# Packed constants, statistics instructions and early scores in a two-layer graph kernel

**Profile.** How to read it: one execution, slowest core, us unless ns; L and a number is a source line. 1 busy time by engine, 2 the same in 40 slices (tenths; PEclk the granted TensorE clock), 3 DMA queues, 4 the chain that set the end, 5 groups by cost and what they waited for, 6 DMA issues and landing times.

```text
span 1677.2 us, 19541 instructions
## 1 busy us (share of the span) xinstructions
PE 1507.6 (90%) x6845; PEld 1079.1 (64%) x6845; DVE 1235.7 (74%) x1403; ACT 1027.0 (61%) x947; POOL 2.1 (0%) x13
## 2 busy tenths in 40 slices
PE   1799999999999997259999999999999999999998
PEld 1455544444554444147778787877787887878887
DVE  4654135444444554899999999999999999999990
ACT  2232101111111112289999999999999999999994
POOL 0000000000000000000000000000000000000000
PEclk9899999999999999569999999999999999999999
DMA  7478688787877778115445554544455444444420
GB/s 256 154 254 296 240 313 310 305 308 308 310 305 295 281 292 314 65 49 178 160 157 167 179 180 163 172 159 156 156 175 175 156 157 175 174 156 159 173 68 10
DMA packets 111415, 338.04 MB, mean 202 GB/s; under 512 B 14480, under 2 KB 65296, under 8 KB 102160
## 3 DMA queue, kind: packets, MB, share of 16 engines
q1 hardware_dynamic: 79888, 312.36, 51.4%
q10 hardware_dynamic: 31488, 25.17, 4.6%
HBM read 321.77 MB, written 15.73 MB: 201 GB/s over the span
## 4 chain that ended last, share of the span: by engine, by line
PE 39%; DVE 28%; issue 28%; DMA 2%; ACT 1%; SPq 1%; DVEq 1%; ACTq 0%
PE psum L709 30%; DVE stage L1149 13%; DVE stage L1158 6%; DVE stage L1137 5%; PE psum L826 2%; PE psum L720 1%; DVE stage L1146 1%; DMA carry<-feats 1%; PE psum L686 1%; PE psum L817 1%; PE psum L735 1%; PE psum L744 1%; PE psum L738 1%; DVE fin L1184 1%; PE psum L695 1%
## 5 line engine op out<-in xcount | busy, mean ns | idle before, releaser
L826 PE MATMUL psum<-probT,feats 128*128 128x256 f32 x2304 | 559.6, 386 | 58.7 <-ACT probT L592 58.7
L826 PEld LDWEIGHTS psum<-probT,feats 128*128 128x128 f32 x2304 | 414.6, 190 | 132.1 <-ACT probT L592 85.6
L709 PE MATMUL psum<-ring_low,gated 128*128 128x512 f32 x864 | 381.8, 596 | 1.1 <-DVE gated L1011 1.1
L1158 DVE CUSTOM_DVE_ANT_0 stage<-stage,mask 128x3072 f32<-128x3072 f32 x96 | 322.4, 3358 | 18.0 <-DVE stage L1149 18.0
L817 PE MATMUL psum<-ident,stage 128*128 128x128 f32 x2304 | 300.4, 273 | 6.2 <-ACT stage L582 6.2
L592 ACT ACTIVATE probT<-psum 128x1024 f32<-128x1024 f32 x288 | 293.7, 1020 | 16.9 <-PE psum L817 16.9
L817 PEld LDWEIGHTS psum<-ident,stage 128*128 128x128 f32 x2304 | 267.2, 141 | 45.6 <-issue 12.5
L709 PEld LDWEIGHTS psum<-ring_low,gated 128*128 128x128 f32 x864 | 164.3, 191 | 194.3 <-issue 191.5
L582 ACT ACTIVATE stage<-stage,negmax 128x3072 f32<-128x3072 f32 x96 | 274.6, 2860 | 22.8 <-DVE negmax L1170 22.0
L572 ACT ACTIVATE mask<-stage,ones 128x3072 uint8<-128x3072 f32 x96 | 274.2, 2857 | 14.6 <-DMA stage<-in_adj_dram 13.2
L1137 DVE SCALAR_TENSOR_TENSOR stage<-r_row,s_col,stage 128x2048 f32<-128x2048 f32 x96 | 225.5, 2349 | 11.3 <-issue 5.9
(11 more groups left out here) (119 smaller groups left out, 827.4 us busy)
## 6 DMA issues: line engine op xcount, KB each, us to landing
ring_low<-in_adj_cols_dram SPq DMA_DIRECT2D x54, 2048.0 KB, 7.7
stage<-in_adj_dram SPq DMA_DIRECT2D x144, 768.0 KB, 5.6
ring_high<-in_adj_cols_dram SPq DMA_DIRECT2D x18, 2048.0 KB, 7.6
stage<-in_adj_dram SPq DMA_DIRECT2D x144, 256.0 KB, 3.1
scratch<-carry ACTq DMA_DIRECT2D x12, 768.0 KB, 8.1
carry<-scratch ACTq DMA_DIRECT2D x6, 1024.0 KB, 9.2
scratch<-in_x_dram SPq DMA_DIRECT2D x6, 512.0 KB, 6.4
carry<-feats ACTq DMA_DIRECT2D x6, 512.0 KB, 8.3
```

The lines of the kernel that those rows point to most:

```text
L709: mm = pe.matmul(acc0[g % 3], gated[:, c * CB + j, :], slot0[:, j, :], start=c == 0 and j == 0, stop=c == NC - 1 and j == CB - 1)
L826: mm = pe.matmul(acc1[qs], feats[:, blk, :], probT[v % 2][:, j * 2 * P:(j + 1) * 2 * P], start=blk == 0, stop=blk == NT - 1)
L1158: vec.tensor_tensor_reduce(half, half, mask[buf][:], 1.0, LOWEST, ALU.subtract, ALU.max, maxes[:, s, c:c + 1]).then_inc(half_max, 1)
```

**Timings so far.**

| | before |
|---|---|
| median of 3 runs | 1678.83 us (1677.36 to 1679.19) |
| the profiled execution | 1678.99 us, span 1677.2 us |
| mean granted clock of TensorE | 0.974 of full |
| PE busy | 1507.6 us (90%) |
| VectorE (DVE) busy | 1235.7 us (74%) |
| ScalarE (ACT) busy | 1027.0 us (61%) |
| moved by DMA | 338.04 MB, mean 202 GB/s |

**Task.**

```
h = relu(layernorm(x))
  xn = layernorm(h) * g_in + b_in                     # layer 1
  gate = one_hot(argmax(softmax(xn @ Wn + bn + gumbel(u))))[:, 1]
  view2 = (adj * gate[:, None] * gate[None, :]) @ xn
  f = sigmoid(concat(xn, view2) @ Wg + bg)
  fused = f * (xn @ W1 + b1) + (1 - f) * (view2 @ W2 + b2)
x = x + layernorm(fused + h) * g_out + b_out
h = relu(layernorm(x))
  H = h @ W.T + b                                     # layer 2
  s, r = H @ a_s, H @ a_r
  e = leaky_relu(adj * s + adj * r.T, 0.2)
  att = softmax(where(adj > 0, e, -9e15), axis=1)
out = x + att @ H
```

**Modification.**

- The seventeen constants, the noise and bn are packed on the host into two arrays and loaded by two transfers.
- In the layernorms sum, mean, centring, square and power are replaced by bn_stats and bn_aggr, one of each per tile. Rectified features are made on ScalarE, one activation per tile with scale and bias, into two buffers by turns.
- The ring's chunks hold 4 tiles, not 8 (CB), so that it is half as large; the memory saved holds tile rows 0 and 1 of layer 2, which are loaded during the last three groups, in twelve transfers with two chunks between them.
- Their masks, and their scores for columns where r is already known (`early_piece`), are made in the last four groups; columns from KNOWN on follow after the last epilogue. These two tile rows no longer use the leaky scores made on TensorE.
- The heads of a group come at the end of its own epilogue on VectorE, and the turn of a group stands at unit 15, not 18, of TensorE's order.

The diff, cut to its core:

```diff
...
-    CB = 8
+    CB = 4
...
+    KNOWN = N - 2 * PW
+    EARLY = 2
+    EH = 2 * EARLY
...
+            early = sb0("early", [P, EARLY * N])
...
             def load_piece(n):
                 if n >= 2:
-                    sp.wait_ge(*piece_vec.at(n - 2, "center_x"))
+                    sp.wait_ge(*piece_act.at(n - 2, "h"))
                 sp.dma_start(tiles(x8[n % 2], PTL), by_tile(x)[:, n * PTL:(n + 1) * PTL, :]).then_inc(x_loaded[n % 2], 16)
             def load_chunk(q):
-                g, c = (q % SUPER, q // SUPER) if q < QS else (q // NC, q % NC)
+                g, c = chunk_at(q)
                 if q >= RINGS:
                     sp.wait_ge(chunk_summed, q - RINGS + 1)
...
             load_piece(0)
-            for src, dst in ((u.rearrange("(t p) k -> p t k", p=P), noise[:]),
-                             (bn.partition_broadcast(P), bn_row[:])):
-                sp.dma_start(dst, src).then_inc(noise_in, 16)
-            for src, dst in ((Wg[0:P, :], wcat[:, 0, 0:P]), (W1, wcat[:, 0, P:2 * P]),
-                             (Wg[P:2 * P, :], wcat[:, 1, 0:P]), (W2, wcat[:, 1, P:2 * P]),
-                             (Wn, wn_sb[:]), (W, wraw[:]),
-                             (bg.partition_broadcast(P), bcat[:, 0:P]), (b1.partition_broadcast(P), bcat[:, P:2 * P]),
-                             (b2.partition_broadcast(P), ROW["b2"]), (g_in.partition_broadcast(P), ROW["g_in"]),
-                             (b_in.partition_broadcast(P), ROW["b_in"]), (g_out.partition_broadcast(P), ROW["g_out"]),
-                             (b_out.partition_broadcast(P), ROW["b_out"]), (b.partition_broadcast(P), ROW["b"]),
-                             (a_s, vecs[:, 0:1]), (a_r, vecs[:, 1:2]),
-                             (b.rearrange("(d k) -> d k", k=1), vecs[:, 2:3])):
-                sp.dma_start(dst, src).then_inc(consts_in, 16)
+            sp.dma_start(parts_sb[:], by_part).then_inc(consts_in, 16)
+            sp.dma_start(rows_sb[:], by_row.partition_broadcast(P)).then_inc(consts_in, 16)
             load_piece(1)
             for q in range(RINGS):
                 load_chunk(q)
             for n in range(2, NP):
                 load_piece(n)
+            ahead = [(s, v, w) for c in range(2) for s in range(EARLY) for v, w in LOADS[c]]
             for q in range(RINGS, QN):
                 load_chunk(q)
-            adj_tiles = adj.rearrange("(t p) c -> t p c", p=P)
-            def load_units(k, s, v, w):
-                cols = slice(v * VB * P, w * VB * P)
-                sp.dma_start(slot[s][:, cols], adj_tiles[k, :, cols]).then_inc(half_full[s][v // (VU // 2)], 16)
-            def load_half(k, s, c):
-                for v, w in LOADS[c]:
-                    load_units(k, s, v, w)
-            sp.wait_ge(chunk_summed, QN - 2)
-            load_half(0, 0, 0)
-            sp.wait_ge(chunk_summed, QN - 1)
-            load_half(1, 1, 0)
-            for s in range(2):
-                load_half(s, s, 1)
+                if q >= QN - 3 * NC and q % 2 == 0 and ahead:
+                    s, v, w = ahead.pop(0)
+                    load_units(s, s, v, w)
             sp.wait_ge(chunk_summed, QN)
-            for s in range(2, SLOTS1):
+            for s in range(EARLY, SLOTS1):
                 for c in range(2):
                     load_half(s, s, c)
...
+            def piece_h(n):
+                act.wait_ge(*piece_vec.at(n, "shift_x"))
+                if n >= 2:
+                    act.wait_ge(h_stored[n % 2], 16 * (n // 2))
+                small, _ = pstat[0]
+                for t in range(PTL):
+                    mm = act.activation(tiles(h8[n % 2], PTL)[:, t, :], tiles(x8[n % 2], PTL)[:, t, :], ACT.Relu,
+                                        scale=small[6][:, t:t + 1], bias=small[7][:, t:t + 1])
+                mm.then_inc(piece_act["h"].sem, 1)
             def piece_seed_h(n):
-                ln_seed(piece_act["seed_h"], piece_vec["power_h"], n, "h", pstat[1])
+                act.wait_ge(*piece_act.at(n, "h"))
+                act.dma_start(by_tile(carry)[:, n * PTL:(n + 1) * PTL, 2 * P:3 * P],
+                              tiles(h8[n % 2], PTL)).then_inc(h_stored[n % 2], 16)
...
             def epilogue(g):
                 epi_exp(g)
-                ln_square(epi_act, epi_vec, g, "out", dlt, sq)
                 ln_seed(epi_act, epi_vec, g, "out", estat)
-                square_next(g)
-                ln_seed(epi_act, epi_vec, g, "next", estat)
+                seed_next(g)
                 epi_turn(g)
+                epi_r(g)
                 if g + 1 < NG - 1:
                     copy_acc(g + 1)
-                epi_r(g)
...
+            early_masks = [[0], [1], [2, 3]]
+            for v in range(-LEAD, NP * PU):
...
+            load_carry(0)
+            copy_acc(0)
+            for g in range(NG - 1):
+                epilogue(g)
+                if g == NG - 4:
+                    for c in range(2):
+                        act.activation(r_parts[64 * c:64 * c + 64, :], r_row[64 * c:64 * c + 64, c * HALF:c * HALF + LW],
+                                       ACT.Copy, scale=SLOPE).then_inc(r_hi_ready, 1)
+                if g >= NG - 4:
+                    for n in early_masks.pop(0):
+                        masks(0, n % EARLY, n // EARLY)
+            copy_acc(NG - 1)
...
             epi_exp(last)
-            relus(0, 0, 0)
-            masks(0, 0, 0)
-            ln_square(epi_act, epi_vec, last, "out", dlt, sq)
             ln_seed(epi_act, epi_vec, last, "out", estat)
-            masks(0, 1, 0)
-            masks(0, 0, 1)
-            square_next(last)
-            relus(0, 1, 0)
-            ln_seed(epi_act, epi_vec, last, "next", estat)
-            relus(0, 0, 1)
+            seed_next(last)
             epi_turn(last)
             epi_r(last)
-            act.wait_ge(heads_vec.sem, heads_vec.all(NG))
-            act.wait_ge(heads_pe.sem, heads_pe.all(NG))
-            masks(0, 1, 1)
-            relus(0, 1, 1)
+            masks(0, 2, 0)
             exps(0, 0, 0, True)
-            masks(0, 2, 0)
             relus(0, 2, 0)
+            exps(0, 1, 0, True)
             exps(0, 0, 1, True)
...
             events = {}
             for e in range(NG - 1):
                 at = start_of(e)
-                for later, part in ((0, lambda e: epi_mix(e, 0)), (1, lambda e: epi_mix(e, 1)), (18, epi_turn),
-                                    (20, epi_h), (21, epi_r)):
+                for later, part in ((0, lambda e: epi_mix(e, 0)), (1, lambda e: epi_mix(e, 1)), (15, epi_turn),
+                                    (17, epi_r), (18, epi_h)):
...
-            open_leaky(0)
             epi_mix(NG - 1, 0)
             epi_mix(NG - 1, 1)
-            add_r(0, 0)
-            open_leaky(1)
-            add_r(1, 0)
-            open_leaky(2)
+            open_leaky(EH)
             epi_turn(NG - 1)
+            epi_r(NG - 1)
             epi_h(NG - 1)
-            add_r(2, 1)
-            epi_r(NG - 1)
-            for n, c in ((3, 1), (4, 0)):
-                open_leaky(n)
-                add_r(n, c)
+            add_r(EH, 0)
...
+            def ln_stats(steps, n, tag, src, stat, tl):
+                small, mv = stat
+                for t in range(tl):
+                    st = vec.bn_stats(mv[:, t, 0:6], src[:, t, :])
+                st.then_inc(steps.sem, 1)
+                vec.wait_ge(steps.sem, steps.at(n, f"stats_{tag}"))
+                for t in range(tl):
+                    st = vec.bn_aggr(mv[:, t, 6:8], mv[:, t, 0:6])
+                st.then_inc(steps.sem, 1)
+                vec.wait_ge(steps.sem, steps.at(n, f"moments_{tag}"))
+                vec.tensor_scalar(small[2], mv[:, :, 7], LN_EPS, None, ALU.add).then_inc(steps.sem, 1)
...
+            def ln_shift(steps, n, tag, stat):
+                small, mv = stat
+                vec.scalar_tensor_tensor(small[7], mv[:, :, 6], -1.0, small[6], ALU.mult, ALU.mult).then_inc(steps.sem, 1)
...
+            def piece_rstd_x(n):
+                ps = piece_vec["rstd_x"]
                 if n >= 1:
-                    vec.wait_ge(*piece_act.at(n - 1, f"normed{PTL - 1}"))
-                ln_center(piece_vec["center_h"], n, "h", tiles(h8, PTL), ch8, pstat[1], PTL)
...
-            piece_parts = {0: piece_center_x, 1: piece_power_x, 2: piece_h, 3: piece_center_h, 4: piece_power_h,
-                           5: piece_rstd_h, 6: piece_xn, 9: piece_z, 10: piece_gate, 11: piece_gated}
+            piece_parts = {0: piece_stats_x, 2: piece_rstd_x, 3: piece_stats_h, 5: piece_rstd_h, 6: piece_xn, 9: piece_z, 10: piece_gate, 11: piece_gated}
...
+                def normalise(t, dst):
+                    small, mv = estat
+                    return vec.tensor_scalar(dst[:, t, :], tiles(y)[:, t, :], mv[:, t, 6:7], small[6][:, t:t + 1],
+                                             ALU.subtract, ALU.mult)
                 def norm_out():
...
+            def early_piece(s, c, a, b, at):
```

(106 more changed lines are left out.)

290 lines of the change are left out of this document (134 added, 156 removed).

**After the run.** The kernel now needs 1.5% less time.

The changed kernel takes 1653.28 us (median of 4 runs, 1652.02 to 1653.49) against 1678.71 us before (median of 4 runs): a ratio of 0.9848 (95% interval 0.9831 to 0.9865), 25.4 us less. The profiled execution took 1653.15 us, its span is 1651.4 us.

The account below looks back on a forecast made before the run. Layer 1 was taken as bound by TensorE, layer 2 by VectorE and ScalarE, leaving gains before the first sum and between last sum and tile row 2: 1678.8 - 8 + 4 - 26 = 1649 us, range 1635 to 1664.

Parts of the forecast that it names:

- the start: Before layer 1's first sum: two waits removed, statistics even, one stall of TensorE left; net 8 us won.
- the sums: Layer 1's sums: TensorE's work unchanged; early scores on VectorE and 6 MB more in the queue cost 4 us.
- the middle: From layer 1's last sum to the first score of tile row 2, 78 us before: 26 us won.
- the first sum 16 us sooner: Ahead of layer 1's first sum: packed loads and the second feature buffer remove waits of 8.4 and 6.8 us, about 16 us.
- TensorE to stall once: Early layer 1: the fifth chunk queues behind a load of x waiting for piece 3's features; about 8 us lost.
- Statistics counted as even: Layernorms: sixteen small statistics instructions per norm in place of three long ones, counted as no change in time.
- the missing squares: Last epilogue: with the squares gone, and other scores moved, the last r_row comes some 14 us sooner.
- the two whole scores and the heads: Behind the last r_row: two pieces of 3.5 us and the heads replace two whole scores, 20 us down to 8.5.
- the 18 us that were said to leave: Last epilogue: scores standing between its steps leave, 18 us, while a 7 us piece comes in.
- where 14 was said: Last epilogue: scores out, one piece in and squares gone bring the last r_row some 14 us sooner.
- The way to slower: Layer 1's sums: 1 MB chunks; transfers 10% short of TensorE add 50 us, about 1700 us; chance of slower overall 0.04.

**Why the prediction was nearly right, and which of its terms were not.**

**What made the kernel faster.** The scores of the first two tile rows of layer 2 no longer stand between the end of layer 1's sums and the first score of tile row 2. TensorE's list of layer 1 ends 1.2 us later than before (658.36 against 657.11 us), and yet the first score of tile row 2 comes 29.0 us sooner (703.48 against 732.46): 45.1 us lie between them where 75.4 did. With those scores alone put back between and behind the steps of the last epilogue it was 65.5 us and the kernel took 1669.7 us, 16.4 more than the 1653.3 us of the changed kernel. So 20.4 of the 30.2 us won there are the scores. The other 9.8 are read from the traces and weren't undone by themselves: there the last group's mixes no longer wait behind the preparation of the leaky scores, and r is made ahead of H and s. Layer 2 runs on VectorE and ScalarE, both busy for over 96% of the stretch from 840 to 1200 us in both kernels, so a later or earlier first row moves the end by nearly as much (29.0 us at tile row 2, 25.8 at the end).

**The total.** The prediction said 1649 us and the kernel took 1653.3, inside the range of 1635 to 1664. Its three terms were 8 us won at the start, 4 us lost in the sums and 26 us won in the middle. The traces have 2.4, 3.6 and 30.2, and 3.2 us given back in layer 2, of which it had nothing. So it came within 4.3 us partly by luck: 5.6 us too much at the start and 4.2 us too little in the middle nearly cancel.

**The start: the step that was mis-sized.** It expected the first sum 16 us sooner and got 14.3 (49.58 against 63.93 us): packed constants and the second feature buffer take away their waits, and part goes back because the features are now made on ScalarE in eight activations of 3.2 us together. One such set starts at 44.03 us; behind it, at 47.12 us, comes the copy for which TensorE's transposes wait until 47.84 us, 6.05 us in all. It expected TensorE to stall once, 8 us, because the fifth chunk's load stands behind the last load of x. The stall came, at that place and from that cause, and took 9.9 us; what was left out is the clock. The granted clock fell to 0.50 (1.2 GHz) in the wait, and the sixteen matmuls behind it took 10.2 us instead of 7.0. The Trainium skill describes such a fall in "TensorE: Matmul & The Clock Gate", section "HAM oscillation — how this bites in real kernels": a TensorE that waits for its data falls to the slow clock and begins the next work cold. The trace agrees, with the 0.50 and the 3.2 us. So the stall cost 13.1 of the 14.3 us; with 1.2 us won back in the first sixteen matmuls (8.6 us where 9.8 were), 2.4 us stayed. With nothing moved but that one load of x, to behind chunk 7, both the wait and the slow stretch are gone, the first mix comes 13.8 us sooner, and the kernel takes 1641.1 us, 12.2 less than the changed kernel.

**The sums.** 4 us were charged for VectorE's extra work and 6 MB more in the queue; 3.6 us were lost, and in the changed kernel all of it is VectorE's side: TensorE waits 3.4 us at 607.33 us for h1 of the third last group (the rectified second layernorm with which the group's epilogue ends on VectorE), and with the early scores put back late the distance from the last but two to the last but one mix is 39.1 us where it is 42.8 with them. No wait of TensorE for a chunk shows after the first 100 us, though DMA moved 349 GB/s from 560 to 590 us. But the 6 MB did slow something that the prediction doesn't name: the small loads of x for the epilogues land 20.1 us after their issue where 8.9 were, and VectorE stands 9.5 us ahead of the fourth last epilogue, waiting for its load. That used up slack without a cost here. In three of the four kernels of the experiments VectorE waited longer for the same load, 12.5 us twice and 13.6 once, and there TensorE did wait for that group's h1, 1.3, 1.4 and 4.8 us; in the fourth they waited 9.3 and 0.4 us. The early loads weren't put back by themselves, and neither was the earlier turn (unit 15, not 18), which leaves an epilogue less time (27.5 us from the second last group's mix to its turn, 33.6 before).

**Statistics counted as even: wrong, and it was hidden by the total.** The prediction took sixteen small instructions per norm for three long ones as no change, and credited the missing squares in the last epilogue alone, with some 3 us. On VectorE the eight and eight of a piece take 2.3 us where sum, centring and power took 3.7, and a square of 1.06 us on ScalarE with the step there and back is gone. In an epilogue that is 1.0 us per norm, 2.0 us in the last. But the epilogues of the last groups are also a chain that ends in a transpose on TensorE, and there the early scores had used up the slack. With the long norms back in the epilogues and all else kept, the kernel took 1665.9 us; its profiled execution was 9.6 us longer than the changed kernel's, 7.7 of them in the sums, in waits for h1 and matmuls partly at half clock, and 2.0 behind them. With the scores late as well the same norms cost 5.3 us (1675.0 against 1669.7), of which TensorE's list shows 5.1, at the one group whose epilogue waited for its load of x. So the shorter norms are partly what made room for the early scores. By the trace they made room for the early loads as well, but no kernel was run without these, and with runs that spread over 7.2 us the sizes are rough.

**The middle.** Predicted 26 us, measured 30.2 from the end of TensorE's list (from the last sum, the prediction's own mark, 78.0 us became 45.1, since H, s and r of the second last group now come ahead of it). That 26 lies near 30 is luck in part: the prediction put all of it down to the scores and the squares, and the scores are 20.4. Behind the last r_row the two whole scores and the heads took 20.3 us and two pieces with the heads take 9.5, 10.8 won where 11.5 was said. From the last epilogue's first step to its h1 38.0 us became 26.3. With the scores alone put back it was 37.6, so 11.3 of the 11.7 us are theirs: 15.2 us of scores stood there and a piece of 6.9 came in (of the 18 us that were said to leave, the last maximum, 3.4, stood behind h1), and two waits of VectorE that stand beside the late scores are gone, 3.5 us for a mask and 1.0 for a leaky product. The shorter norms are worth 2.0 us there with the scores early and 1.8 with the scores late; what takes most of that back against the kernel before isn't found. From h1 to r_row 8.9 us became 4.6, since TensorE makes r ahead of H and s, and no leaky product stands between; so r_row came 15.9 us sooner within the epilogue where 14 was said. The 3.5 us that remain lie ahead of the epilogue, whose mixes no longer stand behind the making of r_parts and the opening of the leaky product. It is 6.2 us from the order of the mixes, less 2.7 for an early piece of VectorE that now ends just ahead of the epilogue. The prediction passed over this and over the new place of r.

**Layer 2's return.** Of the 29.0 us at tile row 2 25.8 reach the end. At 718.16 us VectorE waits 2.46 us for TensorE's leaky product: the exponentials of the first two tile rows are done earlier now, and copies of ScalarE and sums of TensorE with H stand ahead of it.

**The way to slower** that was named, half-size chunks that can't feed TensorE, didn't come about. With the load of x moved there was no wait for a chunk in the whole of layer 1. What came of the fuller queue are the late loads of the epilogues told above.

**What to carry to other kernels.**

When buffers are made smaller, read the issuing queue again: an in-order queue in which one load waits for a late consumer holds every load behind it, and a ring that used to cover that wait (four chunks of 2 MB) may not after (four of 1 MB). Moving one load gave back half as much again as the whole change. Count a stall of TensorE with what follows it: here 9.9 us of waiting cost 13 us. Loads moved ahead have a price for others too: look at how long after its issue a small load lands that shares the DMA engines with them (20.1 us here, 8.9 before). And work moved into idle time costs nothing only as long as the chain that it joins has slack; two parts of a change that use the same slack can't be priced one by one.

**What the runs showed of the hardware.**

Almost the same wait had two outcomes for the clock. In the changed kernel TensorE waited 3.40 us for h1 and then took 3.60 us for eight matmuls; with the last load of x moved behind chunk 7 it waited 3.39 us at the same point of its list and took 6.13 us. TensorE alone, the changed kernel:

```profile
607.33 0.66 PE L730 MATMUL psum<-ident,scratch 128*128 128x128 f32 x4 [3.40 <-DVE scratch L1064]
607.82 3.60 PE L710 MATMUL psum<-ring_mem,gated 128*128 128x512 f32 x8
```

and with the load of x moved:

```profile
595.02 1.12 PE L732 MATMUL psum<-ident,scratch 128*128 128x128 f32 x4 [3.39 <-DVE scratch L1066]
595.93 6.13 PE L712 MATMUL psum<-ring_mem,gated 128*128 128x512 f32 x8
```

The stretches around them have a granted clock of 1.00 (605 to 610 us) and, on average, 0.71 (590 to 600 us): in the second case part of the stretch was at the lower level, 1.2 GHz. The kernels with the longest single waits for h1 ahead of the last sum (5.72 and 4.80 us) also scatter most: 7.2 us between four runs with the long norms, 10.3 us between ten with late scores and long norms, 1.5 us between four of the changed kernel. That the clock makes this scatter is a guess from these waits; the loads of x, which varied from run to run (9.3 to 13.6 us of waiting), could as well, and the runs without a profile don't show it.

One BATCH_NORM_STATS2 over 128x128 took 0.21 us and one BATCH_NORM_AGGREGATE 0.08 us (1.64 and 0.64 us for eight), against 1.22 us for one sum over 128x1024.
